# A long convolution and a quantized feed-forward layer: bare powers in the output table, the input table made from it by a coupling matrix, and the opening in another order

## The chip, the cores and the metric

One Trainium2 chip, all eight cores. Each core works on 16 of the 128 sequence positions ("channels" of the convolution) for all 32 batch rows, and no core talks to another. The metric is device time in microseconds (us) of the slowest core. The engines are TensorE (PE; PEld is its weight load), VectorE (DVE), ScalarE (ACT), GpSimd (POOL) and SyncE (SP), which here only issues transfers.

## The reference, cut to what matters

```python
# convolution: x is (32, 128, 2048), one kernel K of 2048 taps for each of the 128 channels
dt = exp(log_dt); A = -exp(log_A_real) + 1j * A_imag; dtA = A * dt[:, None]      # 64 modes per channel
Ct = (C[..., 0] + 1j * C[..., 1]) * (exp(dtA) - 1) / A
K = 2 * einsum('hn,hnl->hl', Ct, exp(dtA[:, :, None] * arange(2048))).real
y = causal_convolution(x, K) + x * D[:, None]          # written as rfft and irfft of length 4096
y = y * (arange(2048) < length[:, None])[:, None, :]   # a length for each batch row
# feed-forward, rows of 2048, inner width 1024
xb = y.astype(bfloat16)
qg, sg = quant(xb, inv_gate); qu, su = quant(xb, inv_up)   # scale = max|row * inv| / 127, rounded to integers
inter = clip(silu((qg @ w_gate.T) * sg * s_wgate) * ((qu @ w_up.T) * su * s_wup), -10, 10).astype(bfloat16)
qi, si = quant(inter, inv_inter)
out = x + (qi @ w_down.T) * si * s_wdown
```

## The kernel before

**The convolution as matmuls.** A core's 16 channels are 4 groups of 4. A row of 2048 is cut into 16 blocks of 128 and the 32 batch rows lie beside one another, so a channel's x is 128 x 512. With z = exp(dtA) a mode's power series, the product with K splits in three: inside two blocks (`within`, by `tab_t`, a table of shifted K which is written to DRAM as `kpad` and read back skewed), from blocks into states (`states`, by the input table `tab_b`), and from states to later blocks (`from_states`, by the output table `tab_c`). The states hold 64 modes, real and imaginary, on 128 partitions, one for every 256 taps. They are chained by `double(g, n)`, n = 0 to 5: a 128 x 128 matrix `lam` (z to the 256th, as a rotation) times state n is added to state n + 1. Everything is done in float16 as a high part and a low part (the rest), three matmuls for a product; ScalarE makes high parts (`high_part` of x, `high_c`, `high_states`) and VectorE or GpSimd low parts (`low_part`, `low_c`, `low_states`), each behind the other.

**Making the tables.** In the opening VectorE makes z and its powers by doubling (two to the k, k = 0 to 8) from `params`: exponent by a polynomial, sine on ScalarE. A table of 256 taps is the product of 32 fine powers (`z_all`) and 8 coarse ones (`es`): real part by `es[.., 0]` and imaginary by `es[.., 1]`, two multiplications and a sum (L1152, L1171; L1191; GpSimd's L595, L656 and `make_d`, L612 and L616). Before this change one table serves both as output table and, transposed by TensorE (`turn_b`, L1438), as input table. For that each factor must carry the square root of a mode's coefficient, so VectorE takes a complex square root of `g * z` (L1092 to L1132, with two ScalarE square roots L819), and multiplies it into `es` (L1138 to L1143). K itself comes from 16 small matmuls (L1638) of `zt_f` and `z_all`; VectorE adds D to its first tap (L1185), makes its low part (L1193), and SP writes it to `kpad` (L432).

**The order.** Each engine runs its list as written, by semaphores, so an instruction that waits holds all behind it. SP issues x loads into four slots (later two), each after the low part of the x that was there before; GpSimd issues the weight loads, 1 MB each in the program's types (`load_w`: w_gate, then w_up; `load_wd`: w_down), between its own work. `spread` broadcasts 18 rows of scales to all partitions with TensorE, ScalarE copying each out. In `gpsimd`, group 0's second half of the table is made beside VectorE's first half. Group g's stages are, on TensorE, `turn_b(g)`, `states(g)`, `double(g, n)` between other work, `convolve(g, c)`, `turn_y(g)` (L1522, transposes of the result), `turn_q(g, ..)` (L1546, transposes of the rounded input), `gate_up(g, ..)` (L1564), `turn_inner(g)`, `down(g, ..)` (L1604). They are woven: in the loop over i = 2, 3 the convolution of group i, `down(i - 2)` and `gate_up(i - 1)` alternate, and `turn_b(3)` stands between the third and fourth piece of `down(0)`.

## Time and profile before

| | |
|---|---|
| median of 3 runs | 220.03 us (216.39, 220.03, 232.58) |
| profiled execution | 219.75 us |
| its slowest core, first to last instruction | 218.2 us |
| spans of its eight cores | 218.2, 217.2, 215.9, 208.5, 207.6, 214.8, 209.8, 212.9 us |
| busy on core 0: PE, DVE, ACT, POOL | 178.0, 142.7, 90.9, 103.7 us |
| moved by DMA on core 0 | 28.10 MB |

The busy times are of the whole span; what counts in a stage is which wait ends last there. Timeline rows give the start of a run of like instructions, the time they take together, engine and line, what is written and read, and in brackets the idle time before them with what ended it.

### The profile page before, as it was taken

How to read it: one execution, taken by the hardware profiler on the slowest of the kernel's cores; microseconds unless marked ns; L12 is line 12 of the kernel's file. 1: busy time of each engine (PE TensorE's matmuls, PEld its weight loads, DVE VectorE, ACT ScalarE, POOL GpSimd, SP SyncE). 2: the span in 40 equal slices, each digit the busy share in tenths (PEclk: the TensorE clock that was granted, in tenths of full speed). 3: DMA queues.
4: the chain of work that ended last, by engine and by line, in shares of the span. 5: the costliest groups of instructions: out<-in, count | busy, mean ns of one | idle time of the engine just before them, and what ended most of it. 6: DMA issues, size and time to landing. Idle time of an engine off the chain costs nothing.

```text
span 218.2 us, 3509 instructions; the slowest of 8 cores (207.6 to 218.2 us)
## 1 busy us (share of the span) xinstructions
PE 178.0 (82%) x1319; PEld 103.1 (47%) x1333; DVE 142.7 (65%) x308; ACT 90.9 (42%) x144; POOL 103.7 (48%) x127
## 2 busy tenths in 40 slices
PE   0089996776788716989988699999999999999990
PEld 0033423554547504855646447454764455444450
DVE  6999999993211691064989199924639966348652
ACT  2645434446444135845742836461460343340100
POOL 8899669971940027940387086260000052040771
PEclk9999999799999995899999999999999999999997
DMA  4999999995689997199997025980001398000265
GB/s 88 211 208 196 167 157 164 211 156 100 96 138 188 208 229 160 46 153 161 165 161 134 3 91 198 199 187 5 0 3 39 101 136 285 20 0 0 81 175 131
DMA packets 16742, 28.10 MB, mean 129 GB/s; under 512 B 1740, under 2 KB 6092, under 8 KB 16470
## 3 DMA queue, kind: packets, MB, share of 16 engines
q0 software_dynamic: 5312, 12.58, 37.2%
q1 hardware_dynamic: 11414, 15.29, 28.3%
q8 instruction: 11, 0.18, 0.4%
q14 instruction: 5, 0.04, 0.1%
HBM read 36.24 MB, written 4.22 MB: 185 GB/s over the span
## 4 chain that ended last, share of the span: by engine, by line
PE 48%; DVE 25%; DMA 15%; ACT 5%; issue 4%; SPq 2%; ACTq 0%; DVEq 0%
PE mm_ps L1564 12%; DMA qT<-x_conv 11%; PE y_ps L1564 10%; PE y_ps L1604 5%; PE mm_ps L1604 5%; DMA kpad<-q_gate 4%; PE s_ps L1604 3%; DVE wd L1152 3%; PE y_ps L1492 2%; PE tp_ps L1546 2%; PE y_ps L1505 2%; DVE xs L938 2%; DVE q_gate L1263 2%; PE s_ps L1469 2%; DVE lam L1179 1%
## 5 line engine op out<-in xcount | busy, mean ns | idle before, releaser
L1214 DVE TENSOR_TENSOR xs<-tp_ps,inv_gu 128x1024 f32<-128x1024 bf16 x16 | 18.7, 1218 | 23.4 <-PE tp_ps L1522 23.4
L1564 PE MATMUL y_ps<-wu,qT 128*128 128x512 bf16 x124 | 28.5, 379 | 0.2
L1564 PE MATMUL mm_ps<-wg,qT 128*128 128x512 bf16 x122 | 28.4, 379 | 0.3
L648 POOL TENSOR_SCALAR xs<-xs,rs 128x2048 f32<-128x2048 f32 x4 | 7.9, 1978 | 35.4 <-DVE rs L1230 35.4
L643 POOL TENSOR_TENSOR q_gate<-q_gate,sw_u 128x512 f32<-128x512 f32 x8 | 10.0, 1270 | 24.4 <-ACT q_gate L779 24.4
L513 POOL TENSOR_TENSOR u<-x_stage,u 128x512 f16<-128x512 f32 x8 | 9.5, 1196 | 24.3 <-ACT u L714 24.2
L1564 PEld LDWEIGHTS mm_ps<-wg,qT 128*128 128x128 bf16 x128 | 12.1, 98 | 13.2
L1221 DVE TENSOR_REDUCE amax<-xs 128x1 f32<-128x2048 f32 x8 | 18.2, 2278 | 0.1
L1564 PEld LDWEIGHTS y_ps<-wu,qT 128*128 128x128 bf16 x128 | 11.9, 98 | 12.8
L1619 PE MATMUL tp_ps<-wd,pick 10*128 10x512 f32 x8 | 7.4, 1072 | 11.5 <-DMA wd<-s_down 11.5
L1164 DVE SCALAR_TENSOR_TENSOR xst<-s_ps,sign,xst 128x128 f16<-128x128 f32 x21 | 7.2, 344 | 14.2 <-ACT xst L747 14.2
L755 ACT ACTIVATE y<-y_ps 128x512 bf16<-128x512 f32 x16 | 9.3, 596 | 15.4 <-PE y_ps L1505 15.3
L747 ACT ACTIVATE xst<-s_ps,sign 128x128 f16<-128x128 f32 x21 | 7.7, 366 | 15.7 <-PE s_ps L1469 11.0
L772 ACT ACTIVATE qT<-tp_ps 128x1024 bf16<-128x1024 int16 x12 | 11.6, 1017 | 4.5 <-PE tp_ps L1546 4.5
L761 ACT ACTIVATE xs<-xs,rs 128x2048 f32<-128x2048 f32 x4 | 8.0, 1994 | 9.8 <-DVE rs L1230 9.8
L1604 PE MATMUL mm_ps<-wd,tab_t 128*128 128x512 bf16 (+1 forms) x54 | 11.6, 363 | 0.1
L1469 PEld LDWEIGHTS s_ps<-xst,lam 128*128 128x128 f16 x216 | 7.4, 96 | 8.6 <-issue 7.1
L1492 PE MATMUL y_ps<-u,tab_t 128*128 128x512 f16 x36 | 9.7, 379 | 2.1 <-DVE xs L1250 1.1
L1250 DVE SCALAR_TENSOR_TENSOR xs<-y_ps,sc,q_gate 128x512 bf16<-128x512 f32 x8 | 6.0, 748 | 7.8 <-PE y_ps L1564 7.8
L1604 PE MATMUL y_ps<-wd,tab_t 128*128 128x512 bf16 x47 | 11.0, 379 | 0.1
L714 ACT ACTIVATE u<-x_stage 128x512 f16<-128x512 f32 x8 | 5.0, 640 | 13.5 <-DMA x_stage<-x_conv 13.4
L1469 PE MATMUL s_ps<-xst,lam 128*128 128x32 f16 x216 | 8.2, 176 | 2.5 <-DVE xst L1164 2.5
(262 smaller groups left out, 400.4 us busy)
## 6 DMA issues: line engine op xcount, KB each, us to landing
wg<-w_gate POOLq DMA_DIRECT2D x4, 1024.0 KB, 22.5
wu<-w_up POOLq DMA_DIRECT2D x4, 1024.0 KB, 30.3
wd<-w_down POOLq DMA_DIRECT2D x4, 1024.0 KB, 18.3
x_stage<-x_conv SPq DMA_DIRECT2D x10, 256.0 KB, 6.8
inv_gu<-x_tok SPq DMA_DIRECT2D x2, 1024.0 KB, 10.7
out<-inv_gu SPq DMA_DIRECT2D x7, 256.0 KB, 3.2
qT<-x_conv SPq DMA_DIRECT2D x6, 256.0 KB, 7.9
tab_t<-kpad SPq DMA_DIRECT2D x3, 512.0 KB, 6.9
```

The source lines that it names most:

```text
L513: pool.tensor_tensor(out=u_of[g][:, c, 1, :], in0=x_slots[slot_of(n)], in1=u_of[g][:, c, 0, :], op=ALU.subtract).then_inc(u_lo, 1)
L643: pool.tensor_tensor(out=gate, in0=gate, in1=sw_u[:, part], op=ALU.mult).then_inc(weighed, 1)
L648: pool.tensor_scalar(xs[:, 1, :], xs[:, 1, :], rs[:, 1:2], ROUND, ALU.mult, ALU.add).then_inc(t_ready[1], 1)
L755: act.activation(y[:, :, c, :], y_ps[:, c % 2, :].rearrange("p (i b) -> p i b", b=B), ACT.Copy, scale=1.0 / KSCALE).then_inc(y_ready, 1)
L761: act.activation(xs[:, 0, :], xs[:, 0, :], ACT.Copy, scale=rs[:, 0:1], bias=ROUND).then_inc(t_ready[0], 1)
L772: act.activation(qT[:, n // 2, 8 * (n % 2):8 * (n % 2) + 8, :].rearrange("p k t -> p (k t)"), qT_ps[i][n].bitcast(I16), ACT.Copy).then_inc ...
L1214: last = dve.tensor_tensor(out=xs[:, g, part], in0=tp_ps[:, half, :], in1=inv_gu[:, g, part], op=ALU.mult)
L1221: dve.tensor_reduce(amax[:, g:g + 1], xs[:, g, :], axis=AX.X, op=ALU.max, apply_absolute_value=True).then_inc(amax_ready, 1)
L1469: last = pe.matmul(s_of[g][:, c, B * n + B:B * n + 2 * B], lam_of[g][:, w, c, :, :].rearrange("p f n -> p (f n)"), xst_of[g][:, v, c, B * ...
L1492: pe.matmul(y_ps[:, s, :], tab_t_g[:, c, w, 0:P], u[:, c, v, :], start=(w == 0 and v == 0), stop=False, skip_group_check=True)
L1564: last = pe.matmul(gu_ps[n], qT[:, g, k, :], w[:, k, 512 * half:512 * half + 512], start=(k == 0), stop=(k == NB - 1))
L1604: last = pe.matmul(dn_ps[m][n][:, 0:width], qiT_of[m % 2][:, k, :], wd[:, k, first:first + width], start=(k == 0), stop=(k == KIN - 1))
```

## The change

The output table now holds bare powers of z: 16 fine ones (`z_all`, on VectorE) by 16 coarse ones (`es`, on GpSimd, four levels). No root is taken. The coefficient g = w (z - 1) goes into K's factor by ScalarE (`coef_a`, `coef_b`), and g z, as 16-bit high and low parts `g16`, into a 128 x 128 coupling matrix `m_of[g]` for each channel that GpSimd builds like a rotation (`coupling`). `turn_b` multiplies the high and low table by it, 24 matmuls into float32 PSUM instead of 16 transposes; ScalarE takes the high part (`high_b`) and VectorE the low part (`low_b`) of the input table. `coupling(2)` and `coupling(3)` stand behind GpSimd's low half of the group's table. VectorE makes both halves of group 0's table and all of group 1's.

The order of the opening changes: SP loads the scale rows ahead of x; the `spread` matmuls stand differently; GpSimd makes no low part of x before `coupling(0)`, and its later weight loads go after the low parts; K's matmuls come before the warm-up ones. SP's x loads wait, as before, for low parts.

```diff
-LOG_C, NC_E = 5, 32
-LOG_F, NC_F = 3, SUPER // NC_E
+LOG_C, NC_E = 4, 16
+LOG_F, NC_F = 4, SUPER // NC_E
...
-            low_part(0, 1)
-            load_w(0, 12)
-            load_w(1, 0)
-            load_w(1, 4)
...
+            def coupling(g):
+
+                if room_before[g] is not None:
+                    pool.wait_ge(conv_done, CPG * (room_before[g] + 1))
+                for v in range(2):
+                    pool.tensor_tensor(
+                        out=m_of[g][:, v, :, :, :].rearrange("p c f n -> p (c f) n"),
+                        in0=i64[:, :].unsqueeze(1).to_broadcast([P, 2 * CPG, MODES]),
+                        in1=g16[:, v, CPG * g:CPG * g + CPG, :].rearrange("p c f -> p (c f)").unsqueeze(2)
+                        .to_broadcast([P, 2 * CPG, MODES]), op=ALU.mult).then_inc(m_ready, 1)
...
+            pool.wait_ge(g16_ready, 1)
+            coupling(0)
+            for c in range(CPG):
+                low_part(0, c)
             rotation(0)
+            load_w(0, 12)
+            coupling(1)
             for c in range(CPG):
                 low_part(1, c)
+            load_w(1, 0)
+            load_w(1, 4)
             load_w(1, 8)
             load_w(1, 12)
             make_d(2)
             low_part(2, 0)
             low_c(2)
+            coupling(2)
...
             high_part(2, 1)
-            high_part(2, 2)
-            high_c(2)
             y_rows(1, 0)
             y_rows(1, 1)
+            high_c(2)
+            high_part(2, 2)
+            rounded_gate(0)
...
+            def low_b(g, n):
+                hs = slice(2 * n, 2 * n + 2)
+                dve.wait_ge(tb_hi, 2 * g + n + 1)
+                dve.tensor_tensor(out=tab_b[:, hs, 1, :], in0=b_ps[g][:, hs, :], in1=tab_b[:, hs, 0, :],
+                                  op=ALU.subtract).then_inc(tb_ready, 1)
...
                 result(i - 2, 2)
                 if more:
+                    low_b(i + 1, 0)
+                    low_b(i + 1, 1)
                     low_states(i + 1, 0)
...
-                    for w in range(2):
-                        for odd in range(2):
-                            at = SUPER * (2 * c + w) + P * odd
-                            last = pe.transpose(turn_16[g][:, at:at + P], tab_c_of[g][:, c, w, P * (1 - odd):P * (1 - odd) + P],
-                                                ident16[:, :])
+                    for odd in range(2):
+                        for w, v in PARTS:
+                            last = pe.matmul(b_ps[g][:, c, P * odd:P * odd + P],
+                                             tab_c_of[g][:, c, w, P * (1 - odd):P * (1 - odd) + P],
+                                             m_of[g][:, v, c, :, :].rearrange("p f n -> p (f n)"),
+                                             start=(w == 0 and v == 0), stop=(w == 1), skip_group_check=True)
```

Three places of the order follow. First VectorE from its first table product to group 1's first low state, before (`wd` is the room of w_down, which holds early tables; `es` and `z_all` the factors; `tab_c` the table's 16-bit parts; `q_gate` K's parts):

```order
L1152 TENSOR_TENSOR wd<-z_all,es 128x512 [waits z_ready,es_ready]
L1152 TENSOR_TENSOR wd<-z_all,es 128x512
L1171 TENSOR_TENSOR wd<-wd 128x512 [waits prep]
L1175 TENSOR_SCALAR tab_b<-tab_b 1x16 [waits drow_in]
L1179 SCALAR_TENSOR_TENSOR lam<-xs,lam 64x16 [waits lam16_hi]
L1179 SCALAR_TENSOR_TENSOR lam<-xs,lam 64x16 x3
L1185 TENSOR_TENSOR y_ps<-y_ps,tab_b 1x16 [waits k_done,prep]
L1158 TENSOR_TENSOR tab_c<-wd,tab_c 128x2x256 [waits c0_hi] x2
L1152 TENSOR_TENSOR wd<-z_all,es 128x768 x2
L1191 TENSOR_TENSOR wd<-wd 128x768 [waits prep]
L1193 TENSOR_TENSOR q_gate<-y_ps,q_gate 8x512 [waits k_hi]
L1164 SCALAR_TENSOR_TENSOR xst<-s_ps,sign,xst 128x4x32 [waits x_hi0]
```

The same stretch of VectorE in the changed kernel (`z_room` holds both factors, line numbers are the changed kernel's):

```order
L1097 TENSOR_TENSOR wd<-z_room 128x512 [waits z_ready,es_ready]
L1097 TENSOR_TENSOR wd<-z_room 128x512
L1123 TENSOR_TENSOR wd<-wd 128x512 [waits prep]
L1097 TENSOR_TENSOR wd<-z_room 128x512 x2
L1123 TENSOR_TENSOR wd<-wd 128x512 [waits prep]
L1103 TENSOR_TENSOR tab_c<-wd,tab_c 128x2x256 [waits c0_hi]
L1129 TENSOR_TENSOR y_ps<-y_ps,tab_b 1x16 [waits k_done,drow_scaled]
L1103 TENSOR_TENSOR tab_c<-wd,tab_c 128x2x256 [waits c0_hi]
L1132 TENSOR_TENSOR q_gate<-y_ps,q_gate 16x256 [waits k_hi]
L1097 TENSOR_TENSOR wd<-z_room 128x1024
L1117 TENSOR_TENSOR tab_b<-mm_ps,tab_b 128x2x256 [waits tb_hi] x2
L1097 TENSOR_TENSOR wd<-z_room 128x1024
```

Group 0's second half and all of group 1 have moved here, K's low part stands ahead of group 1, and `low_b` of group 0 is inside group 1's products. Second, GpSimd from the half table to the w_up loads, before (`i` is the stacked identity, `x_stage` and `qT` slots of x):

```order
L595 TENSOR_TENSOR wd<-z_all,es 128x512 [waits z_ready,es_ready]
L595 TENSOR_TENSOR wd<-z_all,es 128x512
L598 TENSOR_TENSOR wd<-wd 128x512 [waits pool_step]
L513 TENSOR_TENSOR u<-qT,u 128x512 [waits u_hi] x2
L656 TENSOR_TENSOR wd<-z_all,es 128x256 [waits d0_ready1]
L656 TENSOR_TENSOR wd<-z_all,es 128x256
L659 TENSOR_TENSOR wd<-wd 128x256 [waits pool_step]
L625 TENSOR_TENSOR lam<-i,lam 128x512 [waits lam16_ready]
L625 TENSOR_TENSOR lam<-i,lam 128x512
L513 TENSOR_TENSOR wd<-x_stage,wd 128x512 [waits u_hi] x2
L513 TENSOR_TENSOR wd<-qT,wd 128x512 [waits u_hi] x2
L482 DMA wu<-w_up 128x4x1024 x2
```

And in the changed kernel, from the first coupling (`xst` is where group 0's matrix lies) to the w_up loads:

```order
L586 TENSOR_TENSOR xst<-i,g 128x512 [waits g16_ready]
L586 TENSOR_TENSOR xst<-i,g 128x512
L523 TENSOR_TENSOR u<-x_stage,u 128x512 [waits u_hi] x2
L523 TENSOR_TENSOR u<-qT,u 128x512 [waits u_hi] x2
L615 TENSOR_TENSOR lam<-i,lam 128x512 [waits lam16_ready]
L615 TENSOR_TENSOR lam<-i,lam 128x512
L491 DMA wg<-w_gate 128x4x1024
L586 TENSOR_TENSOR wd<-i,g 128x512 x2
L523 TENSOR_TENSOR wd<-x_stage,wd 128x512 [waits u_hi] x2
L523 TENSOR_TENSOR wd<-qT,wd 128x512 [waits u_hi] x2
L491 DMA wu<-w_up 128x4x1024 x4
```

All four low parts of group 0's x, the last w_gate load and all four w_up loads are now behind the tables. Third, VectorE in the loop at i = 2 in the changed kernel; before, the rows were the same without `low_b` (L1117), `low_states` (L1109) following the third result at once:

```order
L1172 TENSOR_SCALAR sc<-amax 128x1 [waits amax_ready]
L1175 RECIPROCAL rs<-sc 128x1 [waits sc_ready]
L1241 SCALAR_TENSOR_TENSOR y_ps<-y_ps,sc_i,sw_d 128x512 [waits dn_done]
L1251 TENSOR_TENSOR z_room<-y_ps,z_room 128x512 [waits xo_in2,o_scaled]
L1117 TENSOR_TENSOR tab_b<-s_ps,tab_b 128x2x256 [waits tb_hi] x2
L1109 SCALAR_TENSOR_TENSOR xst<-s_ps,sign,xst 128x4x32 [waits x_hi1]
```

## Rows read from the trace of the kernel before

**Rows 1.** Spans and granted clock of two of the eight cores
```profile
core 0: 218.2 us, clock 0.969
core 4: 207.6 us, clock 0.977
```
**Rows 2.** TensorE timeline, core 0, and behind the dots core 4
```profile
54.83 0.73 PE L1457 MATMUL mm_ps<-wd,tab_b 128*128 128x224 f16 x6 [1.11 <-POOL wd L513]
...
72.06 1.07 PE L1522 MATMUL tp_ps<-ident,y 128*128 128x128 bf16 x16 [0.69 <-ACT y L755]
...
86.51 1.91 PE L1438 MATMUL mm_ps<-ident,tab_c 128*128 128x128 f16 x16
...
92.88 1.05 PE L1546 MATMUL mm_ps<-ident,xs 128*128 128x128 bf16 x16 [0.37 <-ACT xs L761]
...
104.22 1.89 PE L1564 MATMUL y_ps<-wu,qT 128*128 128x512 bf16 x8
...
125.87 3.40 PE L1604 MATMUL mm_ps<-wd,tab_t 128*128 128x512 bf16 x15
...
71.21 1.07 PE L1522 MATMUL tp_ps<-ident,y 128*128 128x128 bf16 x16 [0.69 <-ACT y L755]
76.77 1.06 PE L1438 MATMUL mm_ps<-ident,tab_c 128*128 128x128 f16 x16
...
82.04 1.05 PE L1546 MATMUL mm_ps<-ident,xs 128*128 128x128 bf16 x16 [0.37 <-ACT xs L761]
```
**Rows 3.** The chain that ended last: start us, us, what
```profile
46.54 7.75 DMA kpad<-q_gate
...
57.88 23.42 DMA qT<-x_conv
```
**Rows 4.** VectorE timeline, opening, core 0
```profile
14.98 0.29 DVE L1018 TENSOR_SCALAR xs<-xs,sign 128x128 f32<-128x128 f32 x1
...
30.45 2.14 DVE L1152 TENSOR_TENSOR wd<-z_all,es 128x512 f32<-128x512 f32 x2
...
38.26 1.99 DVE L1158 TENSOR_TENSOR tab_c<-wd,tab_c 128x512 f16<-128x512 f32 x2
40.17 3.50 DVE L1152 TENSOR_TENSOR wd<-z_all,es 128x768 f32<-128x768 f32 x2
43.71 1.79 DVE L1191 TENSOR_TENSOR wd<-wd 128x768 f32<-128x768 f32 x1
...
46.02 0.33 DVE L1164 SCALAR_TENSOR_TENSOR xst<-s_ps,sign,xst 128x128 f16<-128x128 f32 x1
46.62 1.23 DVE L1158 TENSOR_TENSOR wd<-wd 128x1024 f16<-128x1024 f32 x1 [0.27 <-ACT wd L730]
```
**Rows 5.** GpSimd timeline, opening, core 0
```profile
26.58 0.62 POOL L584 TENSOR_TENSOR xs<-z_all,xs 128x256 f32<-128x256 f32 x1
...
30.50 3.00 POOL L595 TENSOR_TENSOR wd<-z_all,es 128x512 f32<-128x512 f32 x2 [1.96 <-DVE es L1143]
...
39.66 3.20 POOL L625 TENSOR_TENSOR lam<-i,lam 128x512 f16<-128x512 f16 x2
```
**Rows 6.** Timelines around group 3's turn, core 0: TensorE, VectorE, GpSimd (its last row from 88 us)
```profile
130.83 1.06 PE L1438 MATMUL s_ps<-ident,tab_c 128*128 128x128 f16 x16
...
133.56 2.49 PE L1457 MATMUL s_ps<-u,tab_b 128*128 128x224 f16 x24
...
125.47 4.62 DVE L1214 TENSOR_TENSOR xs<-tp_ps,inv_gu 128x1024 f32<-128x1024 bf16 x4 [4.76 <-PE tp_ps L1522]
...
136.15 0.69 DVE L1306 TENSOR_TENSOR z_all<-y_ps,z_all 128x512 f32<-128x512 f32 x1
...
128.50 2.13 POOL L633 TENSOR_TENSOR tab_c<-tab_b,tab_c 128x1024 f16<-128x1024 f32 x1
...
88.38 2.04 POOL L625 TENSOR_TENSOR lam<-i,lam 128x512 f16<-128x512 f16 x2
```
**Rows 7.** One stretch of core 0: busy of PE, PEld, DVE, ACT, POOL; clock; DMA share; GB/s
```profile
100.00:120.00 20.00, 18.18 (x175) 11.04 (x176) 15.73 (x21) 10.79 (x15) 11.12 (x6) 1.00 0.95 155
```

More of the change, by code:

```diff
@@ L574, in _ @@
+            then(pool.tensor_tensor(out=f_t, in0=es[:, 1, :, :], in1=over_a(coef_b), op=ALU.mult))
             pool.tensor_tensor(out=zt_f, in0=zt_f, in1=f_t, op=ALU.add).then_inc(f_ready, 1)
[L577 to L584 removed]
@@ L597, in _ @@
-            then(last)
-            pool.tensor_tensor(out=d_of[0][:, hs], in0=d_of[0][:, hs], in1=d_part[0][:, hs],
-                               op=ALU.add).then_inc(d0_ready[1], 1)
+            def coupling(g):
[7 more added lines that the diff above has]
+                        .to_broadcast([P, 2 * CPG, MODES]), op=ALU.mult).then_inc(m_ready, 1)
@@ L688, in _ @@
             low_c(3)
+            coupling(3)
             low_part(3, 2)
@@ L949, in _ @@
                 for half in range(2):
-                    for powers in (z_all[:, :, :, :], z32):
-                        dve.memset(powers[HALF * half:HALF * half + HALF, f, :, 0], 1.0 if f == half else 0.0)
+                    dve.memset(z_all[HALF * half:HALF * half + HALF, f, :, 0], 1.0 if f == half else 0.0)
             dve.wait_ge(par_in, 16)
@@ L1088, in _ @@
             dve.wait_ge(ends_ready, 5)
-            dve.scalar_tensor_tensor(out=inv_rows[:, 0, :], in0=iota_t, scalar=ends[:, 0:1], in1=inv_rows[:, 0, :],
-                                     op0=ALU.is_lt, op1=ALU.mult).then_inc(masked, 1)
-            dve.wait_ge(m_root, 1)
-            n = mark(dve.tensor_scalar(root, root, 1e-18, None, ALU.max))
-            gz_ready = mark(dve.scalar_tensor_tensor(out=gz_abs, in0=gz_r, scalar=-1.0, in1=gz_r, op0=ALU.mult, op1=ALU.max))
-            after(n)
@@ L1095, in _ @@
-            n = mark(dve.reciprocal(rec, root))
-            after(gz_ready)
-            gz_ready = mark(dve.tensor_scalar(gz_abs, gz_abs, 0.5, None, ALU.mult))
-            after(n)
-            n = mark(dve.tensor_tensor(out=rec, in0=rec, in1=arg, op=ALU.mult))
-            after(grown)
-            grow = grow_muls(LOG_C - 2)
-            next(grow)
-            after(n)
-            n = mark(dve.tensor_tensor(out=root, in0=root, in1=rec, op=ALU.add))
-            next(grow)
-            after(n)
@@ L1107, in _ @@
-            after(gz_ready)
-            dve.scalar_tensor_tensor(out=arg, in0=root, scalar=0.25, in1=gz_abs, op0=ALU.mult,
-                                     op1=ALU.add).then_inc(m_ready, 1)
-            next(grow)
-            grown = mark(next(grow))
-            dve.scalar_tensor_tensor(out=inv_rows[:, 1, :], in0=iota_t, scalar=ends[:, 0:1], in1=inv_rows[:, 1, :],
-                                     op0=ALU.is_lt, op1=ALU.mult).then_inc(masked, 1)
-            dve.wait_ge(m_root, 2)
-            n = mark(dve.tensor_scalar(ra, ra, 1e-18, None, ALU.max))
@@ L1127, in _ @@
-            then(dve.tensor_tensor(out=rd, in0=rd, in1=pos, op=ALU.mult))
-            top, low = slice(0, HALF), slice(HALF, P)
-            for rows, as_re, as_im in ((top, coef_a, coef_b), (low, coef_b, coef_a)):
-                dve.tensor_tensor(out=as_re[rows, :], in0=rb[rows, :], in1=rd[rows, :], op=ALU.add)
-                n = mark(dve.tensor_tensor(out=as_im[rows, :], in0=rd[rows, :], in1=ra[rows, :], op=ALU.subtract))
-            after(n)
-            dve.wait_ge(z32_ready, 1)
-            a8, b8 = (v.unsqueeze(2).to_broadcast([P, H, NC_F]) for v in (coef_a, coef_b))
@@ new lines, in _ @@
+            grow_add(3).then_inc(z_ready, 1)
+            for g in range(2):
+                dve.scalar_tensor_tensor(out=inv_rows[:, g, :], in0=iota_t, scalar=ends[:, 0:1], in1=inv_rows[:, g, :],
+                                         op0=ALU.is_lt, op1=ALU.mult).then_inc(masked, 1)
+                if g == 0:
+                    dve.wait_ge(g_hi, 1)
+                    dve.tensor_tensor(out=g16[:, 1, :, :], in0=g_f, in1=g16[:, 0, :, :],
+                                      op=ALU.subtract).then_inc(g16_ready, 1)
@@ L1185, in _ @@
             dve.tensor_tensor(out=at_0, in0=at_0, in1=drow, op=ALU.add).then_inc(k_fixed, 1)
-            low_c((c0_hi, 1), 0, first, c0_lo)
             low_c((c0_hi, 2), 0, second, c0_lo)
-            own = slice(0, CPG - 1)
-            after(d_products(d_of[1][:, own], d_part[1][:, own], slice(CPG, 2 * CPG - 1)))
-            dve.tensor_tensor(out=d_of[1][:, own], in0=d_of[1][:, own], in1=d_part[1][:, own], op=ALU.add).then_inc(d_ready, 1)
             dve.wait_ge(k_hi, 1)
@@ L1195, in _ @@
                               op=ALU.subtract).then_inc(k_lo, 1)
+            ones = slice(CPG, 2 * CPG)
+            d_products(d_of[1], d_part[1], ones, 0)
+            low_b(0, 0)
+            low_b(0, 1)
+            after(d_products(d_of[1], d_part[1], ones, 1))
+            dve.tensor_tensor(out=d_of[1], in0=d_of[1], in1=d_part[1], op=ALU.add).then_inc(d_ready, 1)
             low_states(0, 0)
```

332 lines of the change are left out of this document (153 added, 179 removed).

## The prediction

> **What bounds the kernel now.** I read the cores first [rows 1]. The slowest core's span is 218.2 us, the fastest core's 207.6 us, and all run the same program. So I laid their TensorE timelines side by side [rows 2]. From the first transposes of group 0's result (L1522; call this point T) to the transposes of its rounded gate input (L1546; point Q), core 0 takes 92.88 − 72.06 = 20.8 us, core 4 takes 82.04 − 71.21 = 10.8 us. From Q to the end they agree: 218.2 − 92.88 = 125.3 us and 207.6 − 82.04 = 125.6 us. The 10 us between them is a transfer: core 0's chain has one of group 2's x loads taking 23.42 us [rows 3]; ScalarE sits behind it, and TensorE gets its group 2 turn (L1438) at 86.51 instead of 76.77 us.
>
> Ahead of T the end is set by VectorE, which is never idle there [rows 4]: the powers are out at 15 us, then come the complex root and coefficients, and the first table product starts at 30.45, group 0's low halves at 38.26, group 1's product at 40.17, its sum ends at 45.50, the first low state is at 46.02. Behind Q TensorE is nearly always busy, except where VectorE is late. So there are three places to price: start to T, T to Q, and what is added behind Q.
>
> **Start to T.** Up to the powers (15.3 us) nothing changes on the path. Of what follows, the root goes; on VectorE stay the growth to 16 powers, now with fused halves, two products for the coefficients, two 512-wide maskings of some 0.75 us each and two small subtractions. Summing the rows of the same sizes (0.17 to 0.5 us each, about 25 instructions) gives 7.4 us: 22.7 us for the first product. GpSimd grows the other table to 16, three products and a sum per level: by its 0.62 us for 256 elements [rows 5] and about 0.3 us for small ones that is 6.4 us, ready at 21.9, so not last. The first product is 7.7 us earlier.
>
> Then VectorE takes back work. Group 0's second half came from GpSimd (3.00 us for the pair [rows 5]); on VectorE a half costs 2.14 for the pair and, by 1.79 for a sum of 768, at most 1.4 for the sum [rows 4], 3.5 us. Two halves: 29.7. The two low halves (1.99) and K's first and low parts (1 us) end at 33, 7 us ahead of before. So the kernel's K goes to DRAM at about 34 instead of 46.54 us, and its 7.75 us [rows 3] are hidden: the tables it feeds are first wanted at about 55 us, 6.9 us after their load. Its pieces are half as long; twice 7.75 would end at 49.5 and just reach that point. Group 1's products are 1024 wide, not 768; by 3.50 us for two of 768 and 1.79 for the sum [rows 4] they are 4.7 + 2.4 = 7.1 us, and two new low halves of B stand between them (0.7 us each, below): its sum is ready at 41, 4.5 us ahead.
>
> What is queued there: ScalarE's first high states stand behind its high half of that table, so the first low state is at about 43, 3 us ahead of 46.02. GpSimd now does the coupling (3.2 us for the pair by L625 [rows 5]), four low parts of u and the rotation one after another, and its low part of the last x of group 1 waits for a ScalarE copy that is queued behind the fifth high state. TensorE's group 1 states ended at 55.56 in before, after a wait of 1.11 for exactly this [rows 2]; I get 54.1. From there to T TensorE has 16.5 us in before, with a 1.05 us wait for a table that now is early, against 14.6: doubles, windows and three more 1.1 us spreads. T is at 68.7, a gain of **3.4 us** of the 7.7. If nothing were queued it could be 7.7, and if the longer GpSimd queue costs what the root gives, 0.
>
> Here a rule can be weighed. VectorE's products of 512 with both inputs in SBUF take 1.07 us each while GpSimd works, and 1.23 us does 1024 when it is idle [rows 4]; a 512-wide sum with one input in PSUM takes 0.69 us with GpSimd busy [rows 6]. The Trainium skill, "SBUF — State Buffer", section "Who interferes with whom", says that only a VectorE instruction with two SBUF inputs (or in a two-port mode) contends with a GpSimd one that reads SBUF. By that rule, the trace agrees: the new low halves of B read PSUM and cost 0.7. Were it not so, each would be 1.1 and two behind Q would add 0.8 us.
>
> **T to Q.** The x loads of group 2 start when group 1's low parts are done, from about 42 us, when little else moves; even a 23.4 us load started at 53.5 would be in at 77, where its copy stands. So core 0's 10 us of wait goes. But the order has a new wait. Before, ScalarE made group 2's high half ahead of group 1's first y rows; now it comes behind y rows 0 and 1, at T + 4.7 to 5.7. GpSimd's low half then takes 2.1 (row L633 [rows 6]) and, queued behind it, the coupling of group 2, priced by the rotation alone, 2.04 us [rows 6]: T + 10. TensorE's turn of group 2 stood at T + 5.6 on core 4 and now waits to T + 10; it has 24 products instead of 16 transposes, 1.3 for 0.9 us. VectorE's low halves of B are done by T + 12.7, in time. One convolution (1.6), the states (2.5): Q = T + 15.4 = 84.1. Against core 0's 20.8 that is **−5.4 us**; against core 4's it is +4.6. If the coupling were hidden it would be 2 to 4 less.
>
> **Behind Q** only group 3 differs: POOL's low half ends at 130.6 and TensorE turned at 130.83 [rows 6], at once. Now the coupling (2.04) is between: TensorE, in order, waits to 132.7. Then VectorE: its low halves stand behind the third result, which ends at 136.8 [rows 6] since VectorE has been full from 125.5; two of 0.7 end at 138.2. States of group 3 need both: 138.2 instead of 133.56. The rest follows TensorE, whose next work is all queued behind: **+4.7 us**. Bounds: 1.9 + 0.4 (if VectorE were free) and 6.1 (with another 1.4 for VectorE's own later work).
>
> **Weights.** Before, two w_up loads were issued at 14 and two at 55 us; now the last w_gate load goes at about 36 and all four w_up loads at 53.5, behind the last low part of group 1 on GpSimd. Four w_down loads, 4.2 MB, needed from 92 to about 118 us on core 0, at 155 GB/s over a stretch in which the engines were 0.95 busy [rows 7], so 163 when full and 25.7 us for four. w_up with 1.8 MB of other loads (group 2's last x and tables, two of group 3's x, two residuals) then ends at 53.5 + 37 = 90.5, wanted at Q + 11.3 = 95.4 (L1564 on y_ps [rows 2]); w_down, behind it, at 116.2, wanted at Q + 33 = 117.1 (L1604 [rows 2]). Just in time on core 0's pace, and some core may be slower: I take **+1.0 us**, between 0 and 6.
>
> Sum against the profiled execution's 219.75 (218.2 of span, 1.55 around it): 219.75 − 3.4 − 5.4 + 4.7 + 1.0 = 216.65, say **216.7 us**, 1.4% below it and 1.5% below the median of 220.03. A measurement of this kernel tells about 2% from no change, so faster means below 215.6 and slower above 224.4.
>
> **Rivals.**
> *Weights late (slower than before).* One queue decides: w_up at 53.5 and w_down behind it. If eight cores that now load at one time move the 10.2 MB wanted by Q + 33 at 140 GB/s instead of 163, they take 73 us and TensorE waits at L1604 till 126.4, 9 us late: 215.7 + 9.3 = 225. It decides below 160 GB/s. For it: core 0 ran at 163 at best [rows 7]. Against: group 2's x and the tables are out of the way by then. Chance 0.17.
> *New waits hidden.* If VectorE is ahead at group 3, the 4.7 us shrink to 2.3, and with T 2 us earlier: 216.7 − 2.4 − 2 = 212.3. For it: the opening's price comes from products beside a busy GpSimd. Against: VectorE's 11 us without a gap ahead of 136.8. Chance 0.2.
> *Nothing gained ahead of T.* GpSimd's longer queue eats the root's time and T stays at 72: 216.7 + 3.4 = 220.1. For it: TensorE's wait for GpSimd [rows 2]. Chance 0.15.
> *Short pieces.* The pieces of K written to DRAM are 32 instead of 64 bytes, both of them short; before they took 7.75 us [rows 3] beside a full DMA. If they took 16 us and the table load behind them as long as before, T would move by 2 us, to 218.7; counted with the case above. The Trainium skill, "DMA: Bandwidth & Descriptors", section "Specifications", wants 512 bytes or more for line rate, below that a read and write back; no row here parts that from the load beside it.
> *The forecast*, 214 to 219, has 0.48.
>
> **How the numbers follow.** Range: down to the hidden case, up into the late weights: 211.5 to 223. Faster than 2%: the hidden case and a quarter of the forecast, 0.32. Slower: half of the late weights and a little of the third case, 0.12. Within 2%: 0.56.
>
> **What would show it.** VectorE's first table product at 22 to 24 us; K's write at 33 to 35; the first low state at 42 to 44; T at 67 to 70; no core with a long wait for x between T and Q, and Q about 15 us behind T on all; a wait of about 4 us at group 2's turn that ends at GpSimd's coupling; at group 3's states a wait that ends at VectorE's low half of B; T to end near 145 us. Wrong: cores that differ by more than 5 us again, or a wait at L1564 or L1604 on a weight load.

## The result and the profile after

The changed kernel takes 227.79 us (median of 4 runs, 227.59 to 229.46). The kernel before, on the same chip, takes 219.37 us (median of 4). The ratio is 1.0479, with a 95% interval of 1.0373 to 1.0585: slower, where the prediction had 216.7 us and no change as the likeliest. Executions of either kernel fall into a fast and a slower state, so here and below a ratio compares fast ones only, while a median is of all; the profiled executions of e1 and e9 are slow ones. The profiled execution took 227.82 us. Spans of its cores, for [rows 1]:

```profile
core: us from the first to the last instruction, mean granted TensorE clock
core 0: 219.7 us, clock 0.968
...
core 3: 225.4 us, clock 0.967
...
core 7: 226.3 us, clock 0.969
```

The slowest core is now core 7. With T and Q as in the prediction (there L1522 and L1546, here L1477 and L1501), its 226.3 us are T at 76.86, Q at 94.97 and 131.3 behind it. Core 0 of before had 72.06, 92.88 and 125.3. So start to T costs 4.8 us more, T to Q 2.7 less, Q to the end 6.0 more: 8.1 in all.

*The opening.* VectorE's timeline of core 7, for [rows 4]. Its first product was forecast at 22.7 us:

```profile
19.35 0.21 DVE L1011 TENSOR_SCALAR ends<-len_col,ends 128x1 f32<-128x1 int32 x1 [6.87 <-DMA len_col<-lens]
...
26.94 0.61 DVE L1075 TENSOR_SCALAR tab_b<-tab_b 1x16 f32<-1x16 f32 x1 [2.11 <-DMA tab_b<-d_row]
...
30.86 2.97 DVE L1097 TENSOR_TENSOR wd<-z_room 128x512 f32<-128x512 f32 x2
33.87 1.52 DVE L1123 TENSOR_TENSOR wd<-wd 128x512 f32<-128x512 f32 x1
...
43.22 3.11 DVE L1097 TENSOR_TENSOR wd<-z_room 128x1024 f32<-128x1024 f32 x1
46.25 1.28 DVE L1117 TENSOR_TENSOR tab_b<-mm_ps,tab_b 128x512 f16<-128x512 f32 x2
...
49.57 1.23 DVE L1141 TENSOR_TENSOR wd<-wd 128x1024 f32<-128x1024 f32 x1
...
52.17 0.35 DVE L1109 SCALAR_TENSOR_TENSOR xst<-s_ps,sign,xst 128x128 f16<-128x128 f32 x1 [1.38 <-ACT xst L733]
```

VectorE works in program order, and one instruction on a 128-number column (the lengths, four loads of 0.1 KB) held everything behind it for 6.87 us. In before the same instruction ran at 14.2 to 14.5 on all cores and waited 0.26 at most. The page's DMA rows tell why:

```profile
len_col<-lens SPq DMA_DIRECT2D x4, 0.1 KB, 12.2
```

In before that row says 6.7. After the change SP issues the rows first, then x (1 MB at 2.7 us, where before it went at 1.2, ahead of GpSimd's first 1 MB of w_gate at 2.3), then len, the inverse pieces and d_row. Over the cores the wait is 4.5 to 6.9 us, and the first product comes at 26.35 (core 0) to 30.86 (core 7), T at 70.3 to 76.9.

*T to Q.* TensorE of core 7, for [rows 2], then its windows (busy of PE, PEld, DVE, ACT, POOL; clock; DMA share; GB/s):

```profile
76.86 1.05 PE L1477 MATMUL tp_ps<-ident,y 128*128 128x128 bf16 x16
...
86.94 2.72 PE L1388 MATMUL mm_ps<-xst,tab_c 128*128 128x128 f16 x24 [4.38 <-POOL xst L586]
...
92.50 2.63 PE L1412 MATMUL s_ps<-u,tab_b 128*128 128x224 f16 x24
94.97 1.06 PE L1501 MATMUL mm_ps<-ident,xs 128*128 128x128 bf16 x16
```

```profile
82.00:86.00 4.00, 0.56 (x6) 0.30 (x4) 2.97 (x5) 4.00 (x5) 3.33 (x3) 1.00 1.06 166
86.00:90.00 4.00, 3.06 (x26) 2.81 (x27) 0.69 (x1) 0.90 (x3) 4.00 (x4) 0.50 1.07 179
90.00:94.00 4.00, 4.00 (x26) 2.93 (x25) 3.20 (x4) 0.89 (x2) 3.12 (x5) 0.64 1.06 172
```

The turn starts 10.08 us behind T, as forecast. But TensorE had just idled 4.38 us, and its granted clock is 0.50 behind it: the lower level, 1.2 GHz. The turn's 24 products take 2.72 us, against 1.50 for the same 24 below. T to Q is 18.1 us, not 15.4.

*Group 3.* TensorE of core 3, for [rows 6], and one window of the same core:

```profile
129.74 1.89 PE L1559 MATMUL y_ps<-wd,tab_t 128*128 128x512 bf16 x8
133.43 1.50 PE L1388 MATMUL s_ps<-xst,tab_c 128*128 128x128 f16 x24 [1.79 <-POOL xst L586]
134.76 1.89 PE L1559 MATMUL y_ps<-wd,tab_t 128*128 128x512 bf16 x8
138.82 4.09 PE L1412 MATMUL s_ps<-u,tab_b 128*128 128x224 f16 x24 [2.17 <-DVE tab_b L1117]
```

```profile
138.00:142.00 4.00, 3.18 (x18) 2.54 (x19) 0.67 (x2) 0.00 (x0) 1.30 (x2) 0.60 0.72 197
```

Two new waits, where in before this stretch has none, and the 24 products of the states take 4.09 us instead of 2.49 [rows 6]; the window's granted clock is 0.60. The slowest core, 7, does not wait at this turn (it gets there later) but 2.54 us at the states, which take 4.09 us there too. No weight is waited for. The page's groups (busy, mean ns, idle time before them) have for w_up and for w_down:

```profile
L1519 PE MATMUL y_ps<-wu,qT 128*128 128x512 bf16 x128 | 29.2, 379 | 0.0
...
L1559 PE MATMUL mm_ps<-wd,tab_t 128*128 128x512 bf16 (+1 forms) x56 | 13.0, 384 | 0.0
```

### The profile page after: what moved, and what is told of

It reads as the page before. It is cut to its first block, busy times and chain, and to the rows that moved or that the text cites. A ratio compares the mean times of both kernels' runs of the same rounds, so it can differ in the third digit from the quotient of the medians.

```text
span 226.3 us, 3541 instructions; the slowest of 8 cores (219.7 to 226.3 us)
## 1 busy us (share of the span) xinstructions
PE 180.4 (80%) x1359; PEld 104.9 (46%) x1359; DVE 141.6 (63%) x273; ACT 86.2 (38%) x151; POOL 104.8 (46%) x123
## 4 chain that ended last, share of the span: by engine, by line
PE 53%; DVE 20%; DMA 7%; ACT 6%; issue 5%; SPq 4%; POOL 2%; DVEq 0%; ACTq 0%; POOLq 0%
PE mm_ps L1519 11%; PE y_ps L1519 10%; DMA tab_b<-d_row 7%; DVE wd L1097 5%; PE y_ps L1447 3%; PE mm_ps L1559 3%; PE y_ps L1559 3%; PE s_ps L1412 3%; PE y_ps L1460 3%; PE s_ps L1559 3%; PE tp_ps L1580 2%; DVE xs L1159 2%; PE s_ps L1424 2%; SPq L428 2%; PE tp_ps L1501 2%
## 5 line engine op out<-in xcount | busy, mean ns | idle before, releaser
L1519 PE MATMUL y_ps<-wu,qT 128*128 128x512 bf16 x128 | 29.2, 379 | 0.0
L1519 PE MATMUL mm_ps<-wg,qT 128*128 128x512 bf16 x128 | 29.1, 379 | 0.0
L633 POOL TENSOR_TENSOR q_gate<-q_gate,sw_u 128x512 f32<-128x512 f32 x8 | 10.0, 1268 | 24.2 <-ACT q_gate L765 24.2
L1109 DVE SCALAR_TENSOR_TENSOR xst<-s_ps,sign,xst 128x128 f16<-128x128 f32 x21 | 7.3, 346 | 21.6 <-ACT xst L733 21.6
L523 POOL TENSOR_TENSOR u<-x_stage,u 128x512 f16<-128x512 f32 x8 | 10.1, 1267 | 15.8 <-ACT u L703 15.8
L1388 PE MATMUL mm_ps<-xst,tab_c 128*128 128x128 f16 x48 | 5.5, 309 | 13.9 <-DVE tab_c L1103 9.5
L741 ACT ACTIVATE y<-y_ps 128x512 bf16<-128x512 f32 x16 | 9.4, 599 | 16.7 <-PE y_ps L1460 16.6
L1412 PE MATMUL s_ps<-u,tab_b 128*128 128x224 f16 x72 | 9.2, 295 | 5.1 <-issue 2.5
L1559 PE MATMUL mm_ps<-wd,tab_t 128*128 128x512 bf16 (+1 forms) x56 | 13.0, 384 | 0.0
L1388 PEld LDWEIGHTS mm_ps<-xst,tab_c 128*128 128x128 f16 x48 | 4.9, 143 | 15.2 <-issue 15.0
L1097 DVE TENSOR_TENSOR wd<-z_room 128x512 f32<-128x512 f32 (+1 forms) x6 | 11.4, 1917 | 0.0
## 6 DMA issues: line engine op xcount, KB each, us to landing
wg<-w_gate POOLq DMA_DIRECT2D x4, 1024.0 KB, 16.3
```

Source lines behind the costliest of these rows:

```text
L523: pool.tensor_tensor(out=u_of[g][:, c, 1, :], in0=x_slots[slot_of(n)], in1=u_of[g][:, c, 0, :], op=ALU.subtract).then_inc(u_lo, 1)
L633: pool.tensor_tensor(out=gate, in0=gate, in1=sw_u[:, part], op=ALU.mult).then_inc(weighed, 1)
L741: act.activation(y[:, :, c, :], y_ps[:, c % 2, :].rearrange("p (i b) -> p i b", b=B), ACT.Copy, scale=1.0 / KSCALE).then_inc(y_ready, 1)
L1097: last = dve.tensor_tensor(out=to, in0=z_all[:, f, hs, :].unsqueeze(2).to_broadcast([P, m, NC_F, NC_E]), in1=es[:, f, hs, :].unsqueeze(3). ...
L1388: last = pe.matmul(b_ps[g][:, c, P * odd:P * odd + P], tab_c_of[g][:, c, w, P * (1 - odd):P * (1 - odd) + P], m_of[g][:, v, c, :, :].rearr ...
L1412: last = pe.matmul(s_of[g][:, c, 0:SCOLS].rearrange("p (k b) -> p k b", b=B), tab_b[:, c, w, P * odd:P * odd + P], blocks(u_of[g][:, c, v, ...
```

## The experiments

Theory from these traces: (1) small loads behind x on SP's queue make the opening late; (2) the waits for GpSimd's coupling and for VectorE's low half of B, with the clock that falls behind them, make the rest. The rival for (1) was that the queues are full of w_gate and x whatever the order; for (2), that something else behind Q is longer. The experiments ran in four sets, each with its own runs of before: e1 to e4, e5 to e8, e9 and e10, e11 and e12 (the last two on another chip than the first two). From set to set before itself moves (medians 217.5 to 228.4), so times are compared inside a set, and only the parts T, T to Q and Q to end (all cores of the profiled execution) across sets.

**e1_small_first.** Changed kernel, on SP:
```diff
+            (len_col, d_row loads)
             for c in range(CPG):
                 load_x(0, c)
-            (len_col loads, behind them inv pieces, d_row)
+            (inv pieces)
```


> The changed kernel with the four loads of the lengths and the one of D issued by SP ahead of group 0's x loads instead of behind them. Theory A (these tiny loads arrive late behind x and w_gate, and VectorE waits for them in order, 5 to 9 us on the cores): no wait at L1011 or for D, first table product at 22 to 24 us instead of 30.9, T at 69 to 71 instead of 76.9, time 220 to 222 us. Rival B (the loads only cover a wait that comes anyway, for GpSimd's factor table or its busy port): first product not ahead of 27 us and the time 225 to 228.

Measured: 231.6 us (median of 5), before beside it 228.1 (220.4 to 229.7, 7 runs). The len wait fell to 1.6 or less and the one on d_row went, but the first product comes at 28.8 to 33.1 and T at 74.8 to 79.1. VectorE of core 1:

```profile
13.85 0.21 DVE L1011 TENSOR_SCALAR ends<-len_col,ends 128x1 f32<-128x1 int32 x1 [1.36 <-DMA len_col<-lens]
...
31.35 0.42 DVE L1035 TENSOR_TENSOR z_room<-z_room,xs 128x256 f32<-128x256 f32 x1 [9.22 <-DMA xo<-inv_up]
```

The wait went to the next small load behind x that VectorE meets in its order, 8.2 to 9.2 us on all cores. The expectation missed, since it counted the two loads that had waited and not the one whose wait they hid.

**e2_sp_as_before** (SP's order of before: x, rows, len) and **e3_w_late** (only GpSimd's `load_w(0, 0)` moved behind its iota, from 2.35 to 3.8 us):

> The changed kernel with SP's loads in the order of the kernel before: x of group 0, then the scale rows, then the lengths and the rest. Theory A: the lengths land at about 14.3 us as before, D at about 19 or a little later, VectorE hardly waits, but TensorE's spreads start at 11.5; T at 69 to 72, time 220 to 223. Rival B: no gain, 226 to 229, since TensorE's spreads now end only after 29 us and K comes late.

> The changed kernel with only the first w_gate load put behind GpSimd's four fills and the iota, at about 4.3 us instead of 2.35, so behind all four x loads. Theory C (what makes the tiny loads late is that the 1 MB w_gate load is now in the engines ahead of x): the lengths land near 14 us, T near 71, time 220 to 223. Theory D (they are late because they stand right behind x, whatever the weights do): lengths at 17 to 19 us, time 225 to 228.

Measured: 223.19 us (4 runs, 222.97 to 224.69) and 223.02 (4 runs, 221.41 to 224.1). len is used at 13.7 to 16.3 and 13.9 to 16.7 instead of 17.0 to 19.4, the first product comes at 23.1 to 27.5 and 23.3 to 25.9, T at 66.8 to 73.7 and 68.0 to 70.3. T to Q (16.9 to 19.4) and Q to end (129.3 to 133.3) stay. So either x goes out before the first MB of w_gate, or that MB goes later: both take about 3 us off the wait for len, and neither takes it all. The bytes ahead decide it, SP's own and GpSimd's. Averaged over the cores the first product is 3.8 and 4.2 us earlier than in after, and T 4.2 and 5.0: what the opening gains, T keeps. And as T comes earlier, TensorE meets w_down before it has landed, for 0.5 to 2.6 us on three cores of e2 and six of e3. Core 2 of e2:

```profile
121.06 5.02 PE L1559 MATMUL mm_ps<-wd,tab_t 128*128 128x512 bf16 x16 [2.59 <-DMA wd<-w_down]
```

**e4_before_rows_first.** Before, with the rows ahead of x as the change has them:

> The kernel before with only SP's order changed as in the change: scale rows, then x, then the lengths. Theory A: VectorE waits at L1012 until 17 to 19 us on most cores and all behind it is 3 to 6 us late, 222 to 226 us, 1.5 to 3% slower than before. Rival B: the wait is absorbed further on, 219 to 221.

Measured: 217.2 us (216.89 to 217.77), less than before beside it (220.4 at its lowest); neither theory had that. The expected wait on len is there (2.2 to 7.5 us) and T is later (73.9 to 80.0). But T to Q is 10.83 us on seven cores, against 10.8 to 20.8 in before: the wait on the late group 2 x load of [rows 3] is gone there, and on the cores that were slowest in before that is worth more than the opening costs.

**e5_all_small_first.** Changed kernel; SP issues params, rows, len, d_row, inverse pieces, then x; the first w_gate load behind the iota; on ScalarE the f16 halves of group 0's first two x (`high_part(0, 0)`, `(0, 1)`) stand beside the last two.

> The changed kernel with every small load (lengths, D, the sixteen-row inv_gate and inv_up pieces too) issued by SP ahead of group 0's x, the first w_gate load behind GpSimd's iota, and ScalarE's first two x copies behind its g16 work, so that nothing early needs x. Theory A (VectorE's in-order waits for small loads behind x cost the opening; with one of them moved the next one waits): first product at 22.5 to 23.5 us on all cores, T at 66 to 69, T to Q 16.5 to 19 as in the change, Q to end 131, spans 214 to 218, time 216 to 219.5. Rival E (it is the number of transfers, not their place: they stay late): first product after 26 us and time 223 or more.

Measured: 224.07 us (11 runs), ratio to before beside it (225.19, 24 runs) 1.0101, interval 1.0036 to 1.0166. VectorE of core 7:

```profile
12.75 0.21 DVE L1011 TENSOR_SCALAR ends<-len_col,ends 128x1 f32<-128x1 int32 x1
17.87 0.43 DVE L1075 TENSOR_SCALAR tab_b<-tab_b 1x16 f32<-1x16 f32 x1
...
22.13 1.72 DVE L1097 TENSOR_TENSOR wd<-z_room 128x512 f32<-128x512 f32 x2 [0.53 <-POOL z_room L566]
...
40.24 2.06 DVE L1141 TENSOR_TENSOR wd<-wd 128x1024 f32<-128x1024 f32 x1
```

VectorE waits for no load and the product stands at 22.1 on all eight cores, 0.6 from the forecast: for the first product theory (1) holds. T, at 68.35 to 72.5, and the time missed what was expected. Averaged over the cores the first product is 6.8 us earlier than in after and T only 3.7. The waits for loads went to ScalarE, which now stands 1.5 to 3.4 us at each of group 0's four x, between 20 and 31 us; behind it, on core 7, VectorE's `tab_c<-wd,tab_c` waits 3.53 us for ScalarE's half of the table. So e5 is no opening without load waits.

**e6_coupling_early** is e5 with GpSimd's `coupling(g)` of groups 2 and 3 right behind `make_d(g)`; **e7_lowb_early** is e5 with VectorE's two low halves of B ahead of `result(i - 2, 2)`:
```diff
                 scale(i, 0)
-                result(i - 2, 2)
                 if more:
                     low_b(i + 1, 0)
                     low_b(i + 1, 1)
+                result(i - 2, 2)
+                if more:
                     low_states(i + 1, 0)
```


> The same with the coupling matrices of groups 2 and 3 built ahead of the low parts and the low half of the group's table, in time in which GpSimd waits. If the coupling behind low_c is what holds TensorE's turns: T to Q 2 us less than in the run beside it (TensorE's wait at group 2's turn 2.3 instead of 4.4 us), Q to end hardly less (0 to 1 us), because VectorE's low halves of B set group 3's states; time 2 to 3 us less than the run beside it. Rival: GpSimd's low part or ScalarE's copy is last and nothing moves.

> The same as the first of these with VectorE's two low halves of group 3's B ahead of the third result instead of behind it. If they hold the states of group 3, Q to end falls from 131.3 by 1.4 us to about 129.9, T to Q unchanged. Rival (states wait for the turn itself, so for the coupling): Q to end unchanged at 131.

Measured: e6 220.96 us (10 runs), ratio 0.9959 (0.9903 to 1.0015); e7 220.52 (10 runs), 0.9973 (0.9915 to 1.003). Both ratios are below e5's, whose interval does not overlap theirs, if barely. In e6 T to Q is 14.85 (the turn waits 2.3 instead of 4.38), but Q to end 130.6 to 134.7. TensorE of core 3:

```profile
120.92 5.30 PE L1559 MATMUL mm_ps<-wd,tab_t 128*128 128x512 bf16 x12 [2.96 <-DMA wd<-w_down]
```

In e7 Q to end is 128.0 to 129.5 instead of 129.5 to 132.9, below the 129.9 expected. T to Q stays. Core 3 of e7:

```profile
127.11 1.50 PE L1389 MATMUL s_ps<-xst,tab_c 128*128 128x128 f16 x24 [1.78 <-POOL xst L586]
...
131.12 2.46 PE L1413 MATMUL s_ps<-u,tab_b 128*128 128x224 f16 x24 [0.78 <-DVE tab_b L1117]
```

The wait is 1.4 us shorter (2.17 in e5), and the products take 2.46 us on all eight cores, where five cores of e5 had them at 3.9 to 4.1: on those the edit is worth 1.4 + 1.6.

**e8_all_three.** e5 with both edits and `convolve(1, 3)` ahead of `turn_b(2)`.

> All of it, with convolve(1, 3) ahead of group 2's turn on TensorE as well: T at 66 to 69, T to Q 13 to 14.5 (the wait at the turn is filled by the convolution), Q to end 128 to 129.5, spans 210 to 213, time 212 to 215. If the cores still spread by more than 5 us, it is T that spreads, by small loads.

Measured: 218.79 us (4 runs, 217.71 to 219.68), ratio 0.9864, interval 0.9759 to 0.9969. T to Q is 12.73 us (14.3 on core 6), the turn 1.51 with 0.75 of wait. Q to end is 131.4 to 133.5. TensorE of core 3:

```profile
119.59 6.11 PE L1560 MATMUL mm_ps<-wd,tab_t 128*128 128x512 bf16 x16 [3.21 <-DMA wd<-w_down]
```

The prediction's "weights late", small so far (up to 2.6 us in e2, e3 and e5, 1.0 to 3.1 in e6), is 3.2 to 4.9 us on every core, once the other waits no longer give w_down time. That is most of why 212 to 215 was missed; T was also 2 us later than expected.

**e9_wup_early.** e8 with the four w_up loads ahead of GpSimd's `low_part(1, 1)` (on core 3 at 40.7 instead of 55.8 us).

> e8_all_three with the four w_up loads issued by GpSimd ahead of low_part(1,1) (at about 42 us, in GpSimd's idle time before ScalarE's half, instead of at 55.8). In e8_all_three TensorE waits 3.2 to 4.1 us for w_down at 119.6 to 121.4, and its 16 products run at 6.1 us. Theory A (the w_down wait is the backlog of the DMA queues that the late w_up loads leave, and the queues have slack between 40 and 50 us, where core 3 moved 103 GB/s against 150 to 200 around it): w_up lands 10 us or more earlier, w_down has the queues to itself, the wait is under 0.5 us, Q to end 128 to 129 instead of 131.4 to 133.5, T and T to Q unchanged (68 to 71, 12.7), spans 209 to 213, time 214.5 to 216.5. Theory B (w_down is late because its own loads are issued at 84 to 89 us and share the queues with the results' and the x loads, whatever w_up does): wait stays 2.5 to 4, time 218 to 219.5. Theory C (w_up at 42 us takes the queues from the x transfers of group 1 or 2): ScalarE's halves of group 1 come later, T moves to 72 or later or a wait on x in T to Q, time 219 to 222.

Measured: 229.18 us (6 runs, 226.06 to 235.46), ratio 1.0104 (1.0008 to 1.0199). As A said, w_down is waited for no more and Q to end is 127.9 to 130.5. But T is 73.9 to 90.3. TensorE of core 6:

```profile
73.85 1.46 PE L1449 MATMUL y_ps<-u,tab_t 128*128 128x512 f16 x3 [16.32 <-DMA tab_t<-kpad]
```

(This profiled execution, 235.46 us, is the longest of the six.) C in kind: T is late because K's table slices come late, by 1.2 to 16.3 us over the cores. On four cores ScalarE then also waits 3.7 to 5.6 us for x of group 2, and T to Q is 16.1 to 17.8. Four MB put ahead of their loads use up all the slack of K's detour through DRAM.

**e10_before_small_first** gives the kernel before e5's order on SP; **e12_before_halves_late** also moves group 0's halves of x behind the roots on ScalarE and behind the first d tables on GpSimd.

> The kernel before, with SP's order of e5_all_small_first (params, rows, len, d_row, inverse pieces, then x), so that both kernels are compared with the same opening order. It asks whether the change is worth anything once both have it. Theory A (before's first table product stands at 30.5 us for the complex root, not for x, as its VectorE waits for nothing there; x landing some 5 us later stays hidden; and as in e4_before_rows_first the x of group 2 is no longer late): product 30.5, T 72 to 75, T to Q 10.8 on most cores, rest 125 to 126.5, time 213 to 217. Then e5_all_small_first, at 224.07, is slower than it by 7 to 11 us and the change itself costs that. Theory B (the x of group 2 is late by chance or by the w_up loads, not by SP's order): T to Q 14 to 20 on several cores, time 219 to 228. Theory C (x of group 0 is late for the halves): T 76 to 80, time 217 to 222.

> The kernel before with SP's order as in e10_before_small_first (small loads, then x) and the f16 halves of group 0's x moved behind the roots on ScalarE and behind the first d tables on GpSimd, as e5_all_small_first did for the changed kernel. In e10_before_small_first ScalarE, in order, sat 18.6 us at the first half until x landed, and the phases behind it made the first table product 42 to 44 instead of 30.5; T to Q was 10.83 on every core and Q to end 124.7 to 126.4. Theory A (the delay was that order alone): product back at 30.4 to 31, T 71 to 75, T to Q 10.8 on most cores, rest 125 to 126.4, spans 207 to 212, time 211 to 214, under every version of the changed kernel so far; then at an equal opening the change itself costs 5 us or more (e8_all_three 218.8). Theory B (with VectorE and x early again the K slices or the x of group 2 come late as in the kernel before): T to Q 14 to 20 on several cores, time 217 to 228. Theory C (the roots or the halves now wait for PE's row copies, which stood behind them): product 33 to 36, time 215 to 219.

Measured: e10 223.47 us (6 runs), ratio to before beside it (228.37, 11 runs) 0.9932 (0.9894 to 0.997); e12 218.3 (10 runs), ratio to before beside it (217.47, 15 runs) 1.0077 (1.0041 to 1.0113). Product, T, T to Q and Q to end: 41.5 to 43.9, 82.5 to 85.8, 10.83, 124.7 to 126.4 in e10; 28.5 to 28.8, 77.8 to 79.5, 10.83, 124.7 to 127.8 in e12. ScalarE, core 7, of e10 and then of e12:

```profile
22.36 0.63 ACT L714 ACTIVATE u<-x_stage 128x512 f16<-128x512 f32 x1 [20.12 <-DMA x_stage<-x_conv]
```

```profile
41.99 0.63 ACT L712 ACTIVATE wd<-x_stage 128x512 f16<-128x512 f32 x1 [12.92 <-DMA x_stage<-x_conv]
```

and what TensorE of the same core then waits for, the table that ScalarE's next phases make:

```profile
47.36 1.89 PE L1436 MATMUL mm_ps<-ident,tab_c 128*128 128x128 f16 x16 [17.27 <-DVE tab_c L1156]
```

In e10 the phases stand behind a half that waits for x; A missed this (it looked at VectorE's waits, not at ScalarE's order), and T came later than any of the three had it. GpSimd's low part stands behind the same half, so its third w_gate load went at 22.1 to 24.2 us instead of 9.7. e12 moved that wait to group 1's first half, which stands ahead of the high half of that table: another miss. So neither is a clean before with e5's opening. Yet from T on both take about what before takes on its undisturbed cores.

**e11_residual_late.** e8 with SP's two xo loads (0.5 MB) moved from 69.4 us to behind `load_x(3, 2)`, at 116.0 on core 3.

> e8_all_three with SP's two x_tok loads xo (0.5 MB, issued at 69.4 to 72.3 on core 3) moved behind the x load of the third channel of group 3 (118.0 us). They are first needed at 124 us. In e9_wup_early the w_up loads moved ahead took the wait on w_down away (Q to end 127.9 to 130.5) but made K's slices late (T 73.9 to 90.3), so the same bytes fought somewhere else. Theory A (between 50 and 122 us the queues are full and every MB put off is worth 1/150 GB/s = 6.7 us for what is behind it): 0.5 MB less ahead of w_down, which lands 3.3 us earlier; the wait of 3.2 to 4.1 us falls to under 1, Q to end 128 to 129.5, T and T to Q as in e8_all_three (68 to 71, 12.7), time 215 to 217. Theory B (the loads put off now collide with the results' tail: xo lands after 124 and VectorE waits for it at its first sum, ahead of group 3's low states): a wait of 1 to 4 us at that sum, time 218 to 220. Theory C (w_down's landing does not depend on it): the wait stays, time 218 to 219.5.

Measured: 220.61 us (6 runs), ratio 1.0192 (1.013 to 1.0254) to before's 217.47. TensorE waits for w_down no more, and for VectorE instead, 3.3 to 5.2 us over the cores. VectorE and TensorE of core 3:

```profile
119.73 0.69 DVE L1252 TENSOR_TENSOR xo<-mm_ps,xo 128x512 f32<-128x512 f32 x1 [0.77 <-DMA xo<-x_tok]
...
121.83 0.69 DVE L1252 TENSOR_TENSOR xo<-mm_ps,xo 128x512 f32<-128x512 f32 x1 [0.74 <-DMA xo<-x_tok]
```

```profile
126.43 4.64 PE L1414 MATMUL s_ps<-u,tab_b 128*128 128x224 f16 x24 [4.17 <-DVE tab_b L1118]
```

A and B each held in part. w_down landed in time with 0.5 MB less ahead of it. But group 3's states wait 4.17 us for VectorE: 2.7 of it stands there in e9 too, where w_down is early and xo not late, so it is what the wait on w_down had covered (0.64 is left of it in e8); the other 1.5 are the two waits for xo. Behind it the clock is down, and the states take 4.64 us, not 2.46. Q to end is 131.0 to 133.4, no better than e8.

The parts side by side (us, over the eight cores):

| | T | T to Q | Q to end |
|---|---|---|---|
| before | 71.2 to 76.1 | 10.8 to 20.8 | 124.7 to 126.5 |
| e4, e10, e12 (before, other openings) | 73.9 to 85.8 | 10.83 (15.1 once) | 124.7 to 127.8 |
| after | 70.3 to 76.9 | 16.5 to 19.6 | 129.4 to 132.3 |
| e5 | 68.4 to 72.5 | 16.5 to 18.1 | 129.5 to 132.9 |
| e7 | 69.4 to 72.5 | 17.5 to 18.0 | 128.0 to 129.5 |
| e8 | 68.3 to 70.7 | 12.7 to 14.3 | 131.4 to 133.5 |

An estimate from the best of each part: 71.2 + 10.8 + 124.7 = 206.7 for before and 68.3 + 12.7 + 127.9 (e9) = 208.9 for the changed kernel, in spans. By it the change gains 2.9 us ahead of T and gives back 1.9 between T and Q and 3.2 behind Q. No run has all three at once, and in e9 the 127.9 was paid for ahead of T. No version of the changed kernel beat before by over 2%; e8, at 0.9864, came nearest. The lowest median is e4's 217.2, of the kernel before.

## Why the prediction was wrong, point by point

1. *"Up to the powers (15.3 us) nothing changes on the path."* This step failed. It counted VectorE's instructions and not SP's queue, though the diff moves x behind the rows. First product at 30.86 on the slowest core instead of 22.7: **+8.2 us**. e5, which takes VectorE's load waits away, has it at 22.1 on every core; e2 and e3 each get 3 to 5 us of it back, and their T comes at 69.9 and 69.1 on average, near the 68.7 forecast. From the first product to T the forecast was 46.0 us; core 7 took 76.86 − 30.86 = 46.0.
2. *A product pair of 2.14, a half in 3.5 us.* Core 7 took 2.97 + 1.52 = 4.5, as all of it ran beside GpSimd. A sum of 512 is 1.52 there, not at most 1.4. That is 2 us more for the two halves, and yet product to T is 46.0, because other terms were counted too long, among them two: group 1's sum, priced at 2.4, took 1.23 with GpSimd idle (49.57), and from the end of group 1's states to T it was 14.0, not 14.6. That the total is exact is luck; over the other cores it is 44.0 to 46.3.
3. *K hidden.* It held in after: the write went at 43.4 on core 7 and no load ended a wait of TensorE between 50 and 100 us on any core. The price of short pieces could not be told apart. e9 shows the margin.
4. *No more core with a late x of group 2; T to Q 15.4 on all.* The x wait is gone and the coupling ended the wait, at T + 10.08 (forecast T + 10; up to T + 11.7 on two cores). What failed is the step behind it, where the forecast priced TensorE's work as at the full clock: the turn and the convolution ran at the low one. The turn took 2.72 for 1.3, convolution and gap up to the states 2.8 for 1.6, and the states up to Q as forecast (2.5). Together **+2.7 us**.
5. *Behind Q: 4.7.* From the rounded products of w_down (L1604 at 116.07 in before, L1559 at 126.29 after, core 3) to the start of group 3's states it is 7.91 and 12.53 us: 4.6 more: 1.79 and 2.17 of wait, 0.4 for the longer turn, 0.2 of gaps. The forecast had 138.2 − 133.56 = 4.6. What it had not is the clock behind the waits: the states take 1.6 us more. On the slowest core, 7, the same stretch is 12.16 us, with 2.54 of wait at the states, none at the turn, and the first 16 products of w_down at 4.55 instead of 3.62 us. Q to end costs 6.0 there.
6. *Weights +1.0 (0 to 6).* Nothing in after, since TensorE was late itself. With T near the forecast (e2, e3) it is 0.5 to 2.6 us on nine cores of sixteen, in e6 1.0 to 3.1 and in e8 3.2 to 4.9. So the term was real, and a late opening hid it.

On the slowest core: forecast 68.7 + 15.4 + 131.0 = 215.1, measured 226.3; the 11.2 are 8.2 (point 1), 2.7 (point 4) and 0.3 behind Q, where 1.6 of clock stands for the 1.0 of weights. Had point 1 not failed, something like e5's 1.0101 would have come out, an estimate, since e5 also has x later: within 2%, but not the 1.4% gain that was forecast. The rival "new waits hidden" fell. "Nothing gained ahead of T" was nearest for T, which came 4.8 us later than on core 0 of before, but by GpSimd's queue and not by a load. None named a load of the opening.

One gap stays open: why before's x of group 2 is late on some cores and never in e10 and e12. The later opening moves when it is issued; nothing here separates that from the order on the queues.

## What to carry to other kernels

Where a diff moves a load, list everything behind it on the same queue, however small, with the instruction that first needs it and what an in-order engine has queued behind that instruction; a wait of 7 us can hang on 0.1 KB. Look past the first wait, too: e1, e11 and e12 each removed the wait that was seen and met the next in order, so put the whole list into an experiment at once. And a wait put ahead of TensorE is priced at its length plus what the clock costs behind it. Last, where the DMA engines are 0.97 busy and more for 60 us, as on core 7 of after from 60 to 120, moving bytes earlier or later chose who waits (e8, e9, e11).
